# Graph network kernel, one core: a reordered set-up, and where the source rows are made

**Profile.** One profiled execution on the slowest core, in us unless ns is written; L12 is line 12 of the kernel. 1 busy time (PEld: TensorE's weight loads), 2 busy tenths in 40 slices (PEclk: granted clock), 3 DMA queues, 4 the chain that ended last, 5 costly groups with the idle time before them and its releaser, 6 DMA issues.

```text
span 1419.5 us, 27328 instructions
## 1 busy us (share of the span) xinstructions
PE 1288.2 (91%) x9226; PEld 1083.0 (76%) x9226; DVE 1074.2 (76%) x2101; ACT 882.8 (62%) x1815; POOL 980.3 (69%) x990
## 2 busy tenths in 40 slices
PE   0599999999999999699999999899999999999930
PEld 0378777787787878489989998688888888888820
DVE  2367777777777777578788887799999998888840
ACT  0266666666666666456666666577777777777720
POOL 1777777777777771177666661777777777777775
PEclk9999999999999999899999999999999999999975
DMA  6234544444445443357777775876777742333210
GB/s 121 59 85 103 121 105 115 100 115 113 100 108 121 100 115 79 91 133 189 192 190 186 183 187 143 185 175 171 178 174 177 180 110 84 101 96 97 90 61 18
DMA packets 299238, 179.36 MB, mean 126 GB/s; under 512 B 234940, under 2 KB 238350, under 8 KB 299048
## 3 DMA queue, kind: packets, MB, share of 16 engines
q1 hardware_dynamic: 265382, 146.37, 40.5%
q0 software_dynamic: 31360, 30.94, 10.6%
q10 hardware_dynamic: 2358, 0.30, 0.1%
HBM read 120.51 MB, written 60.01 MB: 127 GB/s over the span
## 4 chain that ended last, share of the span: by engine, by line
PE 70%; POOL 17%; issue 6%; ACTq 2%; DVE 1%; DMA 1%; POOLq 1%; ACT 1%; SPq 0%; DVEq 0%
POOL out_rows L660 13%; PE psF L697 10%; PE psM L697 9%; PE psE L697 7%; PE psM L690 6%; PE psG L735 4%; PE psG L697 4%; PE psF L711 4%; PE psF L690 3%; POOL er L604 3%; PE psM L765 3%; PE psM L758 3%; PE psM L756 3%; PE psM L766 3%; PE psE L785 3%
## 5 line engine op out<-in xcount | busy, mean ns | idle before, releaser
L604 POOL DMA_INDIRECT er<-in_x,edges x392 | 390.5, 996 | 146.3 <-issue 119.2
L604 POOL DMA_INDIRECT er<-x_rows,rows x196 | 186.7, 953 | 135.0 <-DVE rows L1424 55.8
L604 POOL DMA_INDIRECT er<-h_rows,rows x196 | 198.8, 1014 | 88.2 <-issue 59.4
L660 POOL DMA_INDIRECT out_rows<-held,edges x196 | 203.2, 1036 | 59.8 <-issue 59.2
L1366 DVE TENSOR_TENSOR_SCAN psM<-same,psM 64x512 f32<-64x512 f32 x98 | 124.2, 1268 | 16.5 <-ACT late L960 9.3
L697 PE MATMUL psM<-bd_c,held 128*128 128x128 f32 x784 | 125.0, 275 | 1.0 <-DVE held L1320 1.0
L697 PE MATMUL psF<-bd_u,f_U 128*128 128x128 f32 x640 | 125.0, 277 | 0.8 <-ACT f_U L972 0.8
L697 PE MATMUL psF<-bd_c,f_xT 128*128 128x128 f32 x640 | 124.7, 277 | 0.0
L697 PEld LDWEIGHTS psM<-bd_c,held 128*128 128x128 f32 x784 | 107.1, 192 | 8.7 <-DVE held L1320 5.1
L980 ACT ACTIVATE f_std<-f_var,eps_c 128x8 f32<-128x8 f32 x196 | 58.0, 296 | 86.3 <-DVE f_var L1308 84.7
L697 PEld LDWEIGHTS psF<-bd_u,f_U 128*128 128x128 f32 x640 | 99.3, 193 | 4.6 <-ACT f_U L972 2.6
(11 more groups left out here) (221 smaller groups left out, 3564.6 us busy)
## 6 DMA issues: line engine op xcount, KB each, us to landing
xd<-in_x SPq DMA_DIRECT2D x98, 256.0 KB
out_rows<-g_out SPq DMA_DIRECT2D x98, 256.0 KB
held<-src_line SPq DMA_DIRECT2D x49, 256.0 KB, 3.6
x_rows<-held SPq DMA_DIRECT2D x98, 128.0 KB
same<-same_line SPq DMA_DIRECT2D x98, 128.0 KB
inv<-inv_line SPq DMA_DIRECT2D x98, 128.0 KB
h_rows<-late SPq DMA_DIRECT2D x98, 128.0 KB
same<-same_line SPq DMA_DIRECT2D x49, 130.0 KB
```

Of the source, the lines that this page charges most:

```text
L604: pool.indirect_dma_start(into, None, table, bass.IndirectOffsetOnAxis(index, 0)).then_inc(s, 16)
L660: pool.indirect_dma_start(out, bass.IndirectOffsetOnAxis(edges[:, SIDX, t:t + 1], 0), held[:, t * H:(t + 1) * H], None, bounds_check=bound ...
```

**Starting point.**

| what | value |
|---|---|
| time, median of 3 runs | 1419.55 us (1417.87 to 1419.65) |
| profiled execution: its time, and its span | 1421.52 us, 1419.5 us |
| PE / DVE / ACT / POOL busy | 91% / 76% / 62% / 69% |
| PE busy by 40ths of the span | `0599999999999999699999999899999999999930` |
| POOL busy by 40ths of the span | `1777777777777771177666661777777777777775` |
| POOL gathers of `x` / of `x_rows` / of `h_rows` | 392 / 196 / 196, about 1 us each |
| POOL scatters to `out_rows` | 196, 1036 ns each |

**Computes.**

```python
# N = 100000 nodes, E = 25000 edges (dst sorted), H = 64, edge attributes 16 wide
def L0(x, src, dst, ea):                    # message passing
    msg = relu(concat([x[dst], x[src], ea]) @ W_m1 + b_m1) @ W_m2 + b_m2
    agg = segment_sum(msg, dst, N)
    upd = relu(concat([x, agg]) @ W_u1 + b_u1) @ W_u2 + b_u2
    return layer_norm(x + upd) * gamma + beta
def sage(h, W_s, W_n, b):
    return h @ W_s + (segment_sum(h[src], dst, N) * inv_deg) @ W_n + b
def L1(x, src, dst):
    return sage(relu(sage(x, W_self1, W_neigh1, b1)), W_self2, W_neigh2, b2)
x = layernorm(x + L0(x, src, dst, ea))
x = layernorm(x + L1(x, src, dst))
```

**Patch.** The indices of the first eight tiles are loaded straight from the inputs, transposed into `early`, and gathered from before the rest of the indices is ready. The six bias vectors come as rows into one tile and are transposed once, in place of single columns. Weights are loaded in two groups with semaphores of their own: what the dense work needs first, then what the edge work needs; the copy of the edge attributes moves from SyncE's queue into ScalarE's, between them. TensorE, ScalarE and GpSimd keep their orders otherwise, but the first dense chunk's matmuls stand ahead of the edge weights' own, the lookup tables are made behind that chunk on VectorE, and `find_rows` is called in `l_place` of the last edge chunk and no longer behind the whole of stage 1. `node_step(m)` is `m` here, as `WITHOUT` is empty; calls of `edge(...)` with an older chunk, which had nothing left to do, are gone.

```diff
             lanes = lambda ap: ap.rearrange("(p t) -> p t", p=OP)
+            sp.dma_start(early_raw[0:EARLY, :], src[0:EARLY * P].rearrange("(t p) -> t p", p=P)).then_inc(early_in, 16)
+            sp.dma_start(early_raw[EARLY:, :], dst[0:EARLY * P].rearrange("(t p) -> t p", p=P)).then_inc(early_in, 16)
...
-            sp.wait_ge(rowf_ready, 1)
+            dense(load_x, 1)
+            sp.wait_ge(lines_in, 16 * 6)
+            sp.wait_ge(ordered, ORDERED)
+            line = lambda ap: ap.rearrange("(a q p) -> q a p", a=2, p=P)
+            for n, s in enumerate((src_line[0:EP], dst_line[1:EP + 1], dst_line[0:EP], dst_line[2:EP + 2])):
+                sp.dma_start(raw[:, n], line(s)).then_inc(raw_in, 16)
+            sp.wait_ge(index_step, I_ROWS)
             sp.dma_start(line(same_line), rowf[:, 3]).then_inc(same_out, 16)
             sp.dma_start(line(src1_line), rowf[:, 4]).then_inc(same_out, 16)
+
+            blocks = lambda at, n: dst_line[at:at + n * LR].rearrange("(q j) -> q j", j=LR)
+            sp.wait_ge(zeroed, 2)
+            for n, (own, before) in enumerate(((l_dst, l_dstb), (l_next, l_nextb))):
+                sp.dma_start(own[:, :, :], dst_line[1 + n:1 + n + EP].rearrange("(a q j) -> q a j", a=2, j=LR)).then_inc(blocks_in, 16)
+                sp.dma_start(before[1:LQ, 0], blocks(1 + n, LQ - 1)).then_inc(blocks_in, 16)
+                sp.dma_start(before[:, 1], blocks(1 + n + (LQ - 1) * LR, LQ)).then_inc(blocks_in, 16)
             sp.wait_ge(attrs_in, 16)
-            sp.wait_ge(zeroed, 1)
-            dense, edge = in_turn(ND), in_turn(NCH)
-            dense(load_x, 1)
+            sp.wait_ge(zeroed, 3)
             sp.wait_ge(same_out, 32)
             for c in range(2):
                 edge(load_ea, c)
                 edge(load_src, c)
...
                 for r in range(ring):
                     pool.wait_ge(stored[r], each * ((steps - 1 - r) // ring + 1))
 
-            pool.wait_ge(flag_ready, 1)
+            def x_rows(t, s):
+                at = [early[:, k * EARLY + t:k * EARLY + t + 1] if t < EARLY else edges[:, kind, t:t + 1]
+                      for k, kind in enumerate((SRC, DSTG))]
+                v = halves(er[:, t // TC % RING])
+                gather(v[:, t % TC, 0], x, at[0], s)
+                gather(v[:, t % TC, 1], x, at[1], s)
+
+            pool.wait_ge(early_step, E_READY)
+            x_rows(0, er_in[0])
+            pool.wait_ge(falls_step, L_FLAG)
             falling = pool.value_load(falls_flag[0:1, 0:1], min_val=0, max_val=1)
...
-                for t in range(c * TC, (c + 1) * TC):
-                    gather(v[:, t % TC, 0], x, edges[:, SRC, t:t + 1], er_in[c % RING])
-                    gather(v[:, t % TC, 1], x, edges[:, DSTG, t:t + 1], er_in[c % RING])
+            for t in range(1, NT):
+                if t == EARLY:
+                    pool.wait_ge(index_step, I_READY)
+                if t % TC == 0:
+                    wait(pool, m_T_ps, count(t // TC - RING))
+                x_rows(t, er_in[t // TC % RING])
...
             pe.wait_ge(pool_consts, 2)
 
-            pe.wait_ge(falls_ready, 1)
-            tr(psE[0][:, 0:P], falls_lane[:, :], ident[:, :]).then_inc(falls_T, 1)
-            pe.wait_ge(rowf_ready, 1)
+            pe.wait_ge(early_step, E_ROWS)
+            tr(psE[1][:, 0:2 * EARLY], early_f[:, :], ident[0:2 * EARLY, 0:2 * EARLY]).then_inc(early_step, 1)
+            pe.wait_ge(falls_step, L_LANES)
+            tr(psE[0][:, 0:P], falls_lane[:, :], ident[:, :]).then_inc(falls_step, 1)
+            pe.wait_ge(dense_step, D_ROWS)
+            tr(psF[0][:, 0:6], vec_rows[:, :, :].rearrange("r h f -> r (h f)"), ident[0:6, 0:6]).then_inc(dense_step, 1)
+            pe.wait_ge(dense_step, D_COLS)
+            pe.wait_ge(dense_w_in, 16 * 13)
+            pe.wait_ge(zeroed, 2)
+            mm(psF[1][:, 0:1], bd_u1[:, :], bu2_c, start=True, stop=True).then_inc(dense_step, 1)
+            pe.wait_ge(index_step, I_ROWS)
             for kind in range(3):
                 for a in range(2):
-                    last = tr([psF[0], psF[1], psG][kind][:, a * TA:(a + 1) * TA], rowf[:, kind, a], ident[0:TA, 0:TA])
-            last.then_inc(edgesT, 1)
-            pe.wait_ge(weights_in, 16 * 34)
-
-            tr(psM[0][0:H, 0:H + 1], w_m2[:, :], ident[0:H + 1, 0:H + 1]).then_inc(w_m2T_ps, 1)
-            pe.wait_ge(zeroed, 1)
-            mm(psM[2][:, 0:1], w_m1[:, :], bu2_c[:, :], start=True, stop=True)
-            mm(psM[2][:, 1:2], bd_u1[:, :], bu2_c[:, :], start=True, stop=True).then_inc(shift_ps, 1)
-            pe.wait_ge(w_m2T_sb, 1)
-            mm(psM[1][0:H + 1, 0:H], w_m2T[:, :], w_u1n[:, :], start=True, stop=True).then_inc(w_comb_ps, 1)
-            pe.wait_ge(w_comb_sb, 1)
-            pe.wait_ge(setup_dve, 1)
-            pe.wait_ge(edges_ready, 1)
+                    last = tr(psM[kind][:, a * TA:(a + 1) * TA], rowf[:, kind, a], ident[0:TA, 0:TA])
+            last.then_inc(index_step, 1)
+            pe.wait_ge(dense_step, D_READY)
+
+            def edge_weights():
+                pe.wait_ge(edge_w_in, 16 * 13)
+                pe.wait_ge(early_step, E_READY)
+                tr(psE[1][0:H, 0:H + 1], w_m2[:, :], ident[0:H + 1, 0:H + 1])
+                pe.wait_ge(falls_step, L_FLAG)
+                mm(psE[0][:, 0:1], w_m1[:, :], bu2_c, start=True, stop=True).then_inc(edge_w_ps, 1)
+                pe.wait_ge(edge_w_sb, W_MSG)
+                mm(psE[1][0:H + 1, 0:H], w_m2T[:, :], w_u1n[:, :], start=True, stop=True).then_inc(edge_w_ps, 1)
+                pe.wait_ge(edge_w_sb, W_COMB)
+                pe.wait_ge(edge_w_sb, W_READY)
+                pe.wait_ge(index_step, I_READY)
+                pe.wait_ge(ordered, FIRST_ROWS)
 
             def transposes(ps, rows, done):
...
+            for i, v in enumerate((b_u1, b_1, b_u2, beta, gamma, b_m1)):
+                act.dma_start(vec_rows[i:i + 1, 0, :], one_line(v)).then_inc(dense_w_in, 16)
+            act.dma_start(cen[:, CB2], b_2.partition_broadcast(P)).then_inc(dense_w_in, 16)
             act.wait_ge(zeroed, 1)
...
-                act.dma_start(cen[lo:lo + H, 1], W_self2).then_inc(weights_in, 16)
-                for into, v in ((bu1_c, b_u1), (b1_c, b_1), (bu2_c, b_u2), (beta_c, beta), (gam_c, gamma)):
-                    act.dma_start(into[lo:lo + H, :], col(v)).then_inc(weights_in, 16)
-            act.dma_start(cen[0:H, 2], W_neigh2).then_inc(weights_in, 16)
-            act.dma_start(cen[H:P, 2], W_self2).then_inc(weights_in, 16)
-            act.dma_start(cen[:, 3], b_2.partition_broadcast(P)).then_inc(weights_in, 16)
-            act.dma_start(w_m1[0:H, 0:H], W_m1[H:2 * H, :]).then_inc(weights_in, 16)
-            act.dma_start(w_m1[H:P, 0:H], W_m1[0:H, :]).then_inc(weights_in, 16)
+                act.dma_start(bd_u1[lo:lo + H, lo:lo + H], W_u1[0:H, :]).then_inc(dense_w_in, 16)
+                act.dma_start(cen[lo:lo + H, CU2], W_u2).then_inc(dense_w_in, 16)
+            for lo in (0, H):
+                act.dma_start(cen[lo:lo + H, CS2], W_self2).then_inc(dense_w_in, 16)
+            act.wait_ge(zeroed, 2)
+            for lo in (0, H):
+                act.dma_start(bd_s1[lo:lo + H, lo:lo + H], W_self1).then_inc(edge_w_in, 16)
+            act.dma_start(w_m1[0:H, 0:H], W_m1[H:2 * H, :]).then_inc(edge_w_in, 16)
...
             for t in range(TC):
-                act.dma_start(w_m1e[EF * t:EF * (t + 1), t, 0:H], W_m1[2 * H:2 * H + EF, :]).then_inc(weights_in, 16)
-            act.dma_start(w_m2[0:H, :], W_m2).then_inc(weights_in, 16)
-            act.dma_start(w_m2[H:H + 1, :], one_line(b_m2)).then_inc(weights_in, 16)
-            act.dma_start(w_u1n[:, :], W_u1[H:2 * H, :]).then_inc(weights_in, 16)
-            act.dma_start(w_n1[0:H, H:P], W_neigh1).then_inc(weights_in, 16)
-            for lo in (0, H):
-                act.dma_start(w_n1[H:H + 1, lo:lo + H], one_line(b_1)).then_inc(weights_in, 16)
-            act.dma_start(bm1_c[:, :], col(b_m1)).then_inc(weights_in, 16)
-
-            act.wait_ge(weights_in, 16 * 34)
...
-            act.wait_ge(setup_dve, 1)
+                act.dma_start(w_m1e[EF * t:EF * (t + 1), t, 0:H], W_m1[2 * H:2 * H + EF, :]).then_inc(edge_w_in, 16)
+            act.dma_start(w_m2[0:H, :], W_m2).then_inc(edge_w_in, 16)
+            act.dma_start(w_m2[H:H + 1, :], one_line(b_m2)).then_inc(edge_w_in, 16)
+            act.dma_start(w_u1n[:, :], W_u1[H:2 * H, :]).then_inc(edge_w_in, 16)
+            act.dma_start(cen[0:H, CL2], W_neigh2).then_inc(edge_w_in, 16)
+            act.dma_start(cen[H:P, CL2], W_self2).then_inc(edge_w_in, 16)
+
+            act.wait_ge(dense_step, D_READY)
+
...
                 ins.then_inc(local_done, 1)
                 dve.wait_ge(local_done, local[0])
 
-            for w in (bd_c, bd_u1, bd_u2, bd_s1, bd_s2, w_m1, w_m1e, w_comb, w_n1, pick, falls_lane, ea):
+            for w in (bd_u1, eps_c):
+                last = V.memset(w[:], 0.0)
+            last.then_inc(zeroed, 1)
```

(173 more changed lines are left out.)

423 lines of the change are left out of this document (188 added, 235 removed).

**Forecast.** The prediction took the kernel as bound by what lies ahead of TensorE's first edge chunk and by the hand-over to stage 2: 1419.5 - 22.5 (set-up) - 9.5 (hand-over) = 1387.5 us, predicted as 1388 us, range 1379 to 1399 us.

**After the run.** Run time stayed within half a per cent, down by 0.4%.

The changed kernel took 1413.73 us (median of 6 runs, 1411.6 to 1415.09) against 1419.22 us (6 runs of before): 0.996 x, interval 0.995 to 0.9971. That is 5.5 us less, where 31 were forecast, and outside the range. The two profiled executions lie further apart (1421.52 and 1412.88 us, spans 1419.5 and 1410.5 us); a step between two traces is good to a microsecond or two.

A forecast was written before the change was run, and what follows sets the result against it.

The forecast's parts named there:

- the wait for the other indices: Set-up, GpSimd: the first eight tiles' 16 gathers of about 1.25 us, from near 8 us, cover it until about 28 us.
- the set-up's gain: Start of the kernel: without the bias-column hold, first edge transposes near 35.5 us in place of 58.13, a gain of 22.5 us.
- a held-back queue: Set-up: reordered DMA queue holds the first edge chunk past 58 us, eats both gains, ends near 1424 us; slower: 0.03.
- The step from 20 to 35.5 us: Set-up, TensorE: dense chunk from near 20 us takes 9.5 us, then about 5 us of edge weights, bias rows and waits.
- The hand-over: Stage 1 to stage 2: rows ready about 13 us earlier; of TensorE's 10.8 us wait for gathers, 9.5 us counted as gain.
- The tail: End of the kernel: scatters on GpSimd start when stage 3 ends, wait only for their own issue, and move forward with it.

**Why the prediction was wrong.**

The direction was right and the size was not: 31 us were forecast, 5.5 us came (1419.22 to 1413.73 us, 0.996 x, interval 0.995 to 0.9971).

**The main cause.** The prediction let the first dense chunk (the first 1024 nodes' matmuls) start when its weights are there, near 20 us. They are (the last constant starts at 19.95 us, and the node rows had landed at about 18.3 us), but TensorE's fixed order puts the six index transposes ahead of that chunk, and VectorE's puts the index conversion ahead of the edge weights. Both engines stand still until the indices have been read back from DRAM: conversion at 30.60 us, TensorE's wait 12.6 us, dense chunk at 33.52 us. Reading the first eight tiles' indices straight from the inputs freed GpSimd's first gathers from this path (5.42 us in place of 29.17), not the path of TensorE; and they did not cover the wait for the other indices, as GpSimd stood 6.4 us until 34.93 us. With this term put right, 22.5 - 13.5 = 9 us were left of the set-up's gain.

**What held the indices.** Two things that no line of the prediction priced. The indices are copied into two padded lines in DRAM and read back from there. The pads of the two lines were written as one number from each of 89 and 88 lanes, and the reads wait for them until 17.98 us (16.65 before). Written as one row each, they let the reads go at 9.91 us, the dense chunk begin at 23.09 us, and the kernel take 1402.1 us, 0.987 x before. The Trainium skill's page "DMA: Bandwidth & Descriptors", section "Why a DMA increments its semaphore by 16 and not by 1", says that a DMA goes to as many engines, 16 at most, as divide the slowest dimension larger than one on both of its sides: 10 for 100 partitions, one for 127. An estimate by that rule puts the pad of 89 numbers, 89 being prime, on one engine, and the pad of 88 on 11. That a row in place of the numbers saves 8.1 us agrees with the first, though no run here changed one pad alone or shows how many engines a transfer used. The second is traffic: the reads took 12.6 us from first issue to conversion where they took 8.2 before (16.65 to 24.82). The 1.6 MB copy of the edge attributes was in flight beside them in both kernels (before, it was issued at 6.26 us and landed 17.4 us later); new are 512 KB of node rows issued ahead of the reads, and the copy's later issue, at 9.91 us. With rows and copy both behind the reads it was 5.3 us, and the kernel took 0.989 x; which of the two weighs more was not separated. The same page's section "Issuing engines are not separate DMA queues" says that DMAs of all issuers run on the same 16 engines and interleave. The runs agree: with nothing changed but SyncE's two pads, the copy that ScalarE issues landed 7.5 us behind its issue in place of 16.0. The forecast named a held-back queue only as the way to a slower kernel; it was real, at a smaller size.

**The step from 20 to 35.5 us** (chunk, edge weights, bias rows) was right in size: 15.5 us forecast, 47.45 - 33.52 = 13.9 us measured.

**The gain did not pass on whole.** The prediction took the start of the first edge transposes for the start of everything. They came 10.7 us earlier, the first product behind the message scan (57.63 us, 64.22 before) 6.6 us, and the rows' look-up at the end of stage 1 (575.37 us, 579.92 before) 4.6 us. The lookup tables had moved between the transposes and the first scan on VectorE, so TensorE waited 3.2 us. Inside that wait, at about 56.7 us, the granted clock fell from 1.00 to 0.50 (2.4 to 1.2 GHz) and stayed there until 63.5 us: 2.08 us for a pair that took 1.13 before. With the scan put ahead of the tables TensorE waited 0.4 us, the pair took 1.12 us and the rows came 3.5 us earlier. That leaves 2.6 of the 6.1 us. They fit the lower level as well, though no run tests it: before, the products were at the higher level 2 us behind the first edge transposes (58.13 us; the pair at 60.13 us took 1.12 us), and in the run with the scan put ahead only 8 us behind them (46.06 us; the pair at 54.29 us). The Trainium skill's page "TensorE: Matmul & The Clock Gate", section "What's actually happening", says that the throttled state is the default and activity releases it. That agrees: the clock fell inside this wait and inside the one of 3.0 us for the bias rows ahead of it (at about 46.4 us).

**The hand-over.** The prediction had the indices of the source rows ready 13 us earlier, with `find_rows` right behind the last look-up, and counted that as 9.5 us. The 13 us were right: 593.96 to 576.36 us is 17.6 us, of which 4.6 come from the set-up. The price of 9.5 us was not. It took TensorE's 10.8 us of waiting for the gathered rows less 1.3 us for the inverse degrees, which are still made at their old place; in fact their line became the wait that ends last (its second part landed at 599.6 us), and TensorE waited 4.5 us for the mean that needs it. The clock had no term at all: behind that wait 32 products took 5.97 us, with the granted clock at 0.50 up to 606 us; they take 3.57 us at 1.00. With the new place of `find_rows` alone, on the kernel before, TensorE's wait was 2.3 us and the 32 products took 7.06 us, which is roughly 10.8 - 2.3 - (7.06 - 3.57) = 5.0 us; the trace gave 4.8 us, the medians 6.0 us (0.996 x). With the reciprocal moved one step forward as well, the changed kernel took 0.9919 x, about 6 us less, 3.5 of which its trace shows: TensorE no longer waits there, and the 32 products take 3.57 us.

**The tail** was right: that the run of scatters at the end waits for its own issue alone and moves with stage 3. They do wait for issue alone, and what was left at the first gather of stage 3 (889.24 to 880.07 us, 9.2 us) was there at the end of the span (9.0 us).

The sum, put right from the traces: set-up 22.5 - 13.5 (dense chunk) + 1.6 (edge weights) - 6.1 (behind the first transposes) = 4.5 us; hand-over 4.8 us; together 9.3 us, against 9.0 us between the two spans. By medians it is 5.5 us, and the new place of `find_rows` alone reaches that; how much of 0 to 4 us the set-up is really worth stays open. With three terms mended at once (one-row pads, earlier reciprocal, scan first) the kernel took 1396.8 us, 0.983 x, with a span of 1389.9 us in the profiled run: near the time that was forecast for the change, but by three edits that it does not contain.

**What to carry to other kernels.**

Before giving an engine an earlier start, read its own instruction order: a matmul with all its operands waits just as long behind a transpose whose input is still in DRAM. Follow each set-up transfer to its landing, the tiny ones too, as two pads of 356 and 352 bytes, one number to a lane, held this path for 8 us. When a wait is taken away, price the next one that lands at the same place (here the inverse degrees) and the products behind it at the lower clock, and count a gain at the first point behind which the engine runs without waits, not at the first instruction that moved.

**What the runs showed that was not expected.**

The granted clock reads 1.00 for 0 to 45 us of after, yet the pair at 36.70 us took 2.08 us, as it does where the row says 0.66, and 1.02 us later on; the same holds before at 51.48 us (2.08 us). In these traces the row reads 1.00 up to its first fall, whatever the level; durations tell it. So the first dense chunk ran at the lower level in both kernels.

The reads of the index lines, 392 KB in all, took 5.3 to 12.6 us from first issue to use (12.6 in after, 10.2 with the one-row pads, 8.2 before, 5.3 with the big transfers behind them): with other transfers in flight they took up to more than twice as long.
